# Reordering the feature, root and offset work of the second layer, and the gated products of the sixth, in a twelve-layer perceiver kernel

**Trace summary.** One profiled execution on the slowest core, in us unless ns is written; L12 is line 12 of the kernel. 1 busy time (PEld: TensorE's weight loads), 2 busy tenths in 40 slices (PEclk: granted clock), 3 DMA queues, 4 the chain that ended last, 5 costly groups with the idle time before them and its releaser, 6 DMA issues.

```text
span 3149.6 us, 70662 instructions
## 1 busy us (share of the span) xinstructions
PE 2851.0 (91%) x27313; PEld 1833.8 (58%) x27313; DVE 1733.2 (55%) x5660; ACT 1316.0 (42%) x3568; POOL 682.2 (22%) x1519
## 2 busy tenths in 40 slices
PE   8999987877889987998679997879999999999898
PEld 7888874555457765566456774534444444444465
DVE  5777766665246666757846665843333333333544
ACT  4655553432258862237538884411111121121221
POOL 2444440000047750004205662100000000000000
PEclk9999999998999997988769998989999999999999
DMA  5111110000011210031001113030000000000000
GB/s 130 48 48 45 47 36 2 2 2 2 4 47 46 48 41 3 5 108 57 6 22 52 40 33 139 2 132 1 1 1 1 1 1 1 1 1 1 1 1 14
DMA packets 125908, 92.25 MB, mean 29 GB/s; under 512 B 41027, under 2 KB 122566, under 8 KB 124230
## 3 DMA queue, kind: packets, MB, share of 16 engines
q1 hardware_dynamic: 125574, 87.74, 9.8%
HBM read 84.02 MB, written 3.67 MB: 28 GB/s over the span
## 4 chain that ended last, share of the span: by engine, by line
PE 53%; DVE 7%; issue 5%; POOL 4%; ACT 2%; DVEq 2%; POOLq 1%; ACTq 0%
PE banks L3306 24%; POOL probs L1208 3%; PE banks L918 2%; PE banks L3722 2%; PE banks L3713 2%; PE banks L3711 2%; PE banks L1650 2%; PE banks L899 1%; POOLq L1209 1%; PE banks L927 1%; PE banks L3367 1%; PE banks L886 1%; PE banks L1888 1%; PE banks L3361 1%; PE banks L1879 1%
## 5 line engine op out<-in xcount | busy, mean ns | idle before, releaser
L1008 ACT ACTIVATE probs<-probs,nbias 128x257 f32<-128x257 f32 x512 | 254.8, 507 | 0.1
L1208 POOL TENSOR_SCALAR probs<-probs,rinv 128x257 f32<-128x257 f32 x512 | 237.1, 483 | 28.5 <-DVE rinv L1102 25.1
L3306 PE MATMUL banks<-Wn,hT 128*64 128x512 f32 x1024 | 226.7, 595 | 0.0
L3306 PE MATMUL banks<-Wz,hT 128*64 128x256 f32 x2048 | 226.4, 379 | 0.0
L3306 PE MATMUL banks<-Wr,hT 128*64 128x512 f32 x1024 | 225.2, 592 | 0.0
L3572 POOL COPY rb<-hT 128x512 f32<-128x512 f32 x32 | 35.8, 1118 | 823.5 <-ACT hT L3379 798.4
L3306 PEld LDWEIGHTS banks<-Wz,hT 128*64 128x64 f32 x2048 | 147.1, 137 | 87.6 <-issue 18.3
L3546 DVE TENSOR_TENSOR pr<-hb,banks 128x512 f32<-128x512 f32 x32 | 22.0, 688 | 297.6 <-PE banks L3361 297.6
L712 POOL TENSOR_SCALAR probs<-probs,rinv 128x257 f32<-128x257 f32 x256 | 120.2, 483 | 207.6 <-DVE rinv L652 207.0
L3306 PEld LDWEIGHTS banks<-Wr,hT 128*64 128x64 f32 x1024 | 73.7, 137 | 132.4 <-issue 127.8
L3306 PEld LDWEIGHTS banks<-Wn,hT 128*64 128x64 f32 x1024 | 70.8, 137 | 132.8 <-issue 129.5
(11 more groups left out here) (630 smaller groups left out, 6463.8 us busy)
## 6 DMA issues: line engine op xcount, KB each, us to landing
kvT<-in_ctx_T SPq DMA_DIRECT2D x192, 128.5 KB
kv<-in_ctx SPq DMA_DIRECT2D x64, 128.0 KB
kv<-in_ctx SPq DMA_DIRECT2D x32, 256.0 KB
W<-in_L_ffn_W_T SPq DMA_DIRECT2D x2, 2048.0 KB
Wr<-in_L_ffn_w_hh_T SPq DMA_DIRECT2D x1, 4096.0 KB
Wn<-in_L_ffn_w_hh_T SPq DMA_DIRECT2D x1, 4096.0 KB
Wz<-in_L_ffn_w_hh_T SPq DMA_DIRECT2D x1, 4096.0 KB
v_last<-v_last SPq DMA_DIRECT2D x192, 8.0 KB, 1.6
```

The source lines that it names most:

```text
L1008: i = e.activation(s, s, ACT.Exp, bias=self.nbias[v][:, r:r + 1], scale=self.scale, accum_out=self.rows_sum[v][:, r:r + 1])
L1208: e.tensor_scalar(s, s, self.rinv[v][:, r:r + 1], 1.0, ALU.mult, ALU.mult)
L3306: mm = e.matmul(self.bank[b][hf * BATCH:(hf + 1) * BATCH, 0:n], lhs, rhs, start=start, stop=stop, tile_position=(0, hf * BATCH))
```

**Old kernel.**

| | us |
|---|---|
| median of three runs | 3151.24 (3150.47 to 3157.19) |
| the profiled execution's own time | 3151.34 |
| its span | 3149.6 |
| TensorE busy | 2851.0 (91%) |
| VectorE busy | 1733.2 (55%) |
| ScalarE busy | 1316.0 (42%) |
| GpSimd busy | 682.2 (22%) |

**Task.**

```python
# second layer, x = x + L0_attn(layernorm(x))
q, k, v = src @ Wq + bq, src @ Wk + bk, src @ Wv + bv        # 16 heads of 64
Q, K = elu(q) + 1.0, elu(k) + 1.0
o = Q (K^T v) / (Q . sum(K) + EPS)                           # within each batch
x = _layer_norm(src + o @ Wo + bo, g1, be1)
y = gelu(x @ W1 + b1) @ W2 + b2
return _layer_norm(x + y, g2, be2)

# sixth layer, x = x + L1_ffn(layernorm(x))
inh = sigmoid(x @ Wr / temperature)                          # 8 experts
w = exp(-abs(inh - 1/e) / 0.1) * in_zone;  fb = exp(-abs(inh - 1/e) / 0.3)
w = where(w.sum() < 1e-8, fb of its two largest, normalised, w);  w = w / max(w.sum(), 1e-8)
h = silu(x @ Wg[e]) * (x @ Wu[e])
out = sum over e of w[e] * (h @ Wd[e])
```

**Change tried.** Second layer: in the first run, odd chunks use banks 4 and 5, and the exponentials get four buffers, so that a chunk waits for the one two before it. Within the rounds VectorE makes a chunk of features before it adds values and projections, not after. The last transpose of a round goes to the values' bank and waits for other things. ScalarE does chunk 6's exponentials around the root of the norm, moves the ReLU of chunks 5 and 6, and loads the tables of the root and of Gelu by one-element activations at chosen places. The offsets be1 and b2 are summed once, and be2 is added to the residual stream, both by GpSimd; VectorE's second norm has six parts in place of eight steps with those adds.

Sixth layer: the gated products of the first four pairs stand between the steps of the routing, the expert outputs have four banks (4, 5, 7, 6) in place of two, and the additions run up to four pairs behind and catch up two at a time.

The core of the diff:

```diff
-        self.ex = [sb("ex", [P, R4]) for _ in range(2)]
+        self.ex = [sb("ex", [P, R4]) for _ in range(4)]
+    def feature_bank(self, r, c, t):
+        return self.bank[t if r or c % 2 == 0 else 4 + t]
     def features(self, e, r, c):
-            self.feature_ready.wait_ge(e, f + t - 1)
-            e.matmul(self.bank[t][:, :], ...
+            self.feature_ready.wait_ge(e, f + t - (1 if r else 3))
+            e.matmul(self.feature_bank(r, c, t)[:, :], ...
+    def turns_bank(self, s, n):
+        return self.bank[self.VALUES if (s, n) == (3, 1) else self.TURNS]
     def project(self, e, r, s, n):
-        self.oT_ready.wait_ge(e, 8 * r + 2 * s + n)
+        if (s, n) == (3, 1):
+            self.values_ready.wait_ge(e, 8 * r + 8)
+        else:
+            self.oT_ready.wait_ge(e, 8 * r + 2 * s + n)
     def turn_x1(self, e, r):
-        self.values_ready.wait_ge(e, 8 * r + 8)
+        self.oT_ready.wait_ge(e, 8 * r + 8)
     def act(self, e):
             if more:
-                self.exp_features(e, r + 1, 5)
+                self.exp_feature(e, r + 1, 5, 0)
+                self.exp_feature(e, r + 1, 5, 1)
             self.take_turned(e, r, 3, 0)
+            if more:
+                self.relu_key(e, r + 1, 5)
             self.take_turned(e, r, 3, 1)
+            self.load_table(e, ACT.Sqrt)
+            self.norm.act(e)
             if more:
-                self.exp_features(e, r + 1, 6)
-            self.norm.act(e)
-            if r == 3:
+                self.exp_feature(e, r + 1, 6, 0)
+            else:
                 for q in range(3):
                     self.next_root(e, q)
...
             e.activation(self.x1T[:, :], self.bank[self.VALUES][:, :], ACT.Identity, ...
+            if more:
+                self.exp_feature(e, r + 1, 6, 1)
+                self.relu_key(e, r + 1, 6)
+            self.load_table(e, ACT.Gelu)
+    def load_table(self, e, function):
+        e.activation(self.warm[:, :], self.prog.ones[:, 0:1], function)
+    def exp_feature(self, e, r, c, t):
+        f, b = 16 * r + 2 * c + t, (self.bq, self.bk)[t]
+        self.feature_mm.wait_ge(e, f + 1)
+        self.feature_ready.wait_ge(e, f - 3)
+        e.activation(self.ex[2 * (c % 2) + t][:, :], self.feature_bank(r, c, t)[:, :], ACT.Exp, bias=b[:, c:c + 1])...
+    def relu_key(self, e, r, c):
+        self.feature_exp.wait_ge(e, 16 * r + 2 * c + 2)
+        bank = self.feature_bank(r, c, 1)
+        e.activation(bank[:, :], bank[:, :], ACT.Relu, bias=self.bk[:, c:c + 1])...
     def dve(self, e):
                 if u < 7:
                     self.within_batch(e, r, u + 1)
+                if more and u - 1 in self.CHUNK_AT:
+                    self.make_features(e, r + 1, self.CHUNK_AT[u - 1])
                 if s < 3:
                     self.add_values(e, r, s + 1, j)
                 if j == 1 and s:
                     self.add_y(e, r, s - 1)
-                if more and u - 1 in self.CHUNK_AT:
-                    self.make_features(e, r + 1, self.CHUNK_AT[u - 1])
...
-            e.tensor_tensor(four(self.s1), four(self.s1), row4(self.be1), ALU.add)
+            e.tensor_tensor(four(self.s1), four(self.s1), row4(self.be1_b2), ALU.add)
     def second_norm(self, e, r, part):
-        if part == 0:
-            e.tensor_tensor(four(self.s2), four(self.s2), row4(self.b2), ALU.add)
-        if part == 4:
-            e.tensor_tensor(four(self.s2), four(self.s2), row4(self.be2), ALU.add)
-        if part == 5:
+        if part == 4:
+            self.x_offset.wait_ge(e, r + 1)
             e.tensor_tensor(x, x, self.s2[:, :], ALU.add)
     def pool(self, e):
+        e.tensor_tensor(self.be1_b2[:, :], self.be1[:, :], self.b2[:, :], ALU.add)...
+            e.tensor_tensor(x, x, row4(self.be2), ALU.add).then_inc(self.x_offset.up(), 1)

 class L1Ffn(Stage):
+    DOWN = (4, 5, 7, 6)
     def pe(self, e):
-                self.x_done.wait_ge(e, n - 1)
+                self.x_done.wait_ge(e, n - 3)
+                if self.DOWN[n % 4] == 6:
+                    self.inh_ready.wait_ge(e, 1)
-                    i = e.matmul(bank[4 + z]...
+                    i = e.matmul(bank[self.DOWN[n % 4]]...
     def dve(self, e):
-        for _ in range(2):
+        for first in (0, 2):
             RD("top", "left", ALU.max)
+            self.gate_dve(e, first)
             ...
             TT("pick", "pick", "key", ALU.add)
+            self.gate_dve(e, first + 1)
...
-        for n in range(N + 1):
-            ...
+        done, N = 0, E * (NT // 4)
+        for n in range(4, N):
+            self.gate_dve(e, n)
+            while done < n and done < 2 * (n - 3):
+                self.add_dve(e, done)
+                done += 1
+        self.add_dve(e, N - 1)
```

More of the change, by code:

```diff
@@ L40 @@
     "pick_ready": "diag_ready", "logit_ready": "bo_added", "logit_mm": "scored", "gated_ready": "nbias_ready", "gate_ready": "A_ready",
-    "ga_ready": "inverted",
+    "ga_ready": "inverted", "k_added": "bias_products", "k_rot": "diag_ready",
 }
@@ L1296, in __init__ @@
         self.hT = sb("hT", [P, 4 * R4])
+        self.be1_b2, self.warm = sb("be1_b2", [P, P]), sb("warm", [P, 1])
         self.norm_signals()
         self.norm = Norm4(self, 2 * N)
+        self.be1_b2_ready, self.x_offset = sig("be1_b2_ready", 1), sig("x_offset", N)
         self.feature_mm, self.feature_exp, self.key_relu = sig("feature_mm", 16 * N), sig("feature_exp", 16 * N), sig("key_relu", 8 * N)
@@ L1352, in features @@
             self.n_yT.wait_ge(e, 4)
-            self.feature_ready.wait_ge(e, f + t - 1)
-            e.matmul(self.bank[t][:, :], W[:, c * P:(c + 1) * P], self.prog.yT[:, r * R4:(r + 1) * R4],
+            self.feature_ready.wait_ge(e, f + t - (1 if r else 3))
+            e.matmul(self.feature_bank(r, c, t)[:, :], W[:, c * P:(c + 1) * P], self.prog.yT[:, r * R4:(r + 1) * R4],
                      start=True, stop=True).then_inc(self.feature_mm.up(), 1)
@@ L1398, in project @@
         self.n_yT.wait_ge(e, 4)
-        self.oT_ready.wait_ge(e, 8 * r + 2 * s + n)
+        if (s, n) == (3, 1):
+            self.values_ready.wait_ge(e, 8 * r + 8)
+        else:
+            self.oT_ready.wait_ge(e, 8 * r + 2 * s + n)
         for q in range(4):
-            i = e.transpose(self.bank[self.TURNS][:, q * P:(q + 1) * P], self.o_tok[s % 2][:, (4 * n + q) * P:(4 * n + q + 1) * P], self.prog.ident[:, :])
+            i = e.transpose(self.turns_bank(s, n)[:, q * P:(q + 1) * P], self.o_tok[s % 2][:, (4 * n + q) * P:(4 * n + q + 1) * P], self.prog.ident[:, :])
         i.then_inc(self.o_turned.up(), 1)
@@ L1474, in take_turned @@
         self.onto_mm.wait_ge(e, 4 * r + s - 1)
-        e.copy(self.oT[s % 2][:, n * 512:(n + 1) * 512], self.bank[self.TURNS][:, :]).then_inc(self.oT_ready.up(), 1)
+        e.copy(self.oT[s % 2][:, n * 512:(n + 1) * 512], self.turns_bank(s, n)[:, :]).then_inc(self.oT_ready.up(), 1)
+    def load_table(self, e, function):
+        e.activation(self.warm[:, :], self.prog.ones[:, 0:1], function)
     def exp_features(self, e, r, c):
[L1478 to L1485, removed]
+        self.exp_feature(e, r, c, 0)
+        self.exp_feature(e, r, c, 1)
+        self.relu_key(e, r, c)
+    def exp_feature(self, e, r, c, t):
+        f, b = 16 * r + 2 * c + t, (self.bq, self.bk)[t]
+        self.feature_mm.wait_ge(e, f + 1)
+        self.feature_ready.wait_ge(e, f - 3)
+        e.activation(self.ex[2 * (c % 2) + t][:, :], self.feature_bank(r, c, t)[:, :], ACT.Exp, bias=b[:, c:c + 1]).then_inc(self.feature_exp.up(), 1)
+    def relu_key(self, e, r, c):
+        self.feature_exp.wait_ge(e, 16 * r + 2 * c + 2)
+        bank = self.feature_bank(r, c, 1)
+        e.activation(bank[:, :], bank[:, :], ACT.Relu, bias=self.bk[:, c:c + 1]).then_inc(self.key_relu.up(), 1)
     def dve(self, e):
@@ L1526, in dve @@
             e.drain()
-            e.tensor_tensor(four(self.s1), four(self.s1), row4(self.be1), ALU.add)
+            self.be1_b2_ready.wait_ge(e, 1)
+            e.tensor_tensor(four(self.s1), four(self.s1), row4(self.be1_b2), ALU.add)
             e.drain()
@@ L1533, in dve @@
             e.drain()
-        for part in range(7):
+        for part in range(6):
             self.second_norm(e, self.ROUNDS - 1, part)
@@ L1547, in second_norm @@
         if part == 4:
-            e.tensor_tensor(four(self.s2), four(self.s2), row4(self.be2), ALU.add)
-        if part == 5:
+            self.x_offset.wait_ge(e, r + 1)
             e.tensor_tensor(x, x, self.s2[:, :], ALU.add)
-        if part == 6 and r < 3:
+        if part == 5 and r < 3:
             self.next_statistics(e, r)
@@ L1556, in make_features @@
         for t in range(2):
-            f, bank = 16 * r + 2 * c + t, self.bank[t]
+            f, bank = 16 * r + 2 * c + t, self.feature_bank(r, c, t)
             self.weight_mm.wait_ge(e, 8 * (r - 1))
@@ L1564, in make_features @@
                 self.key_relu.wait_ge(e, 8 * r + c + 1)
```

(37 more changed lines are left out.)

**Outcome.** Run time went down by 1.7%.

The changed kernel takes 3098.62 us (median of four runs, 3094.68 to 3110.30) beside 3152.59 us for the kernel before (four runs): a ratio of 0.9833 with a 95% interval of 0.9819 to 0.9848, 54 us faster.

A forecast was written before the change was run, and what follows sets the result against it. No engine was taken as full where the change acts: TensorE idles behind short chains through ScalarE and VectorE. The second layer's 30 us and the sixth's 7 sum to 37; with a little lost to new waits, 3116 us, range 3102 to 3132.

The forecast's parts named there:

- The order within the rounds: Second layer's rounds: making features earlier on VectorE gives back some 4 of 17 us of TensorE's waiting, since additions are delayed.
- The round's end: Ends of the second layer's rounds: earlier root 9 us, MLP products less at half clock 4, transposes in another bank 3.
- the root: Second layer's norm: its 9.9 us wait for the root, behind chunk 6's exponentials and a table load, loses about 9.
- the MLP's clock: Second layer: less idle time ahead of the MLP may spare TensorE part of its half-clock products, 4 us.
- the transposes: Second layer: the transpose in another bank gives about 3 us over four rounds.
- the dropped additions: Second layer's last norm: additions dropped from VectorE give 1.5 us.
- The first run: Second layer's first features: second pair of banks cuts the chunk period from 3.46 to some 2.2 us, 9 us in all.
- The offsets: Second layer's last norm: additions of offsets dropped from VectorE, 1.5 us.
- The sixth layer: Four gated pairs move ahead into the routing, 10.4 us, and lengthen it by 2.8 us: 7 us gained.
- The way to a slower kernel: Fifteen woven chunks: VectorE waits some 2.7 us each for exponentials, 40 us cancel the gain, 3155 us; chance of slower 0.03.

**Why the prediction was wrong: the order on VectorE was sized at 4 us and gave 18.**

The direction was right, and time went at every place that the prediction named. One of its reasons was wrong, that later additions would take back most of what VectorE's new order gives, and the part of TensorE's clock was put too low.

**The order within the rounds: 4 us forecast, 18 measured; this is the step that failed.** In rounds 0 to 2 of the second layer the next round's features are made between a round's products, in the stretch from its first product of values to its last projection. The prediction saw that TensorE waited some 17 us there for query features, and granted only 4 of them to making the features earlier, "since it delays the additions behind them". With VectorE's order changed alone the kernel took 3138.29 us beside 3156.61, 18.3 us less, and the three stretches lost 17.7 us; with the order alone put back in the changed kernel the time was 3118.08 us, 15.5 us given back. This is the main cause of the difference between forecast and result: beyond the 4 us forecast, 12 to 14 of its 17 us. In each of those three stretches TensorE's wait for query features went from 5.7 to 0.3 us with the order alone. The delay that was set against it cost next to nothing: in round 0's stretch no product on TensorE waited for the values or the projection that VectorE added later, and one weight load waited 0.2 us.

The prediction had taken VectorE's time ahead of the features as work that only changes places. A part of it was idle time: VectorE stood for up to 2.01 us at the addition of a projection that TensorE was still working out, while the first exponential of the chunk was ready. In round 0's stretch 4.3 us went that way, and 2.8 us in each of the next two rounds; with the features first this wait is gone in rounds 0 and 1 of the kernel with the order alone changed. Its wait for the values' product fell as well, from 4.5 to 2.5 us in round 0 and from 5.1 to 3.3 in round 1.

The Trainium skill, "TensorE: Matmul & The Clock Gate", says under "Architectural detail: the array is 16× 32×32, not 1× 128×128" that ScalarE's and VectorE's queues are strictly first in, first out. The trace before agrees: the chunk's first exponential ended at 543.37 us and its ReLU at 544.91, VectorE was idle until 545.32, and nothing that stood behind the addition began.

**The round's end: 16 us forecast (9 for the root, 4 for the MLP's clock, 3 for the transposes), 25.6 measured alone; the clock is the term that was too small.** With ScalarE's order at a round's end and the last transposes changed alone, the kernel took 3129.08 us beside 3154.66, 25.6 us less by the medians, 19 to 30 us by the 95% interval. The stretches from a round's last projection to the next round's first product of values, or to the layer's end, lost 20.0 us together. Of these, 8.6 us are the root that comes earlier, as forecast: TensorE's idle time ahead of the transposes of the norm's result fell from 4.42, 4.78 and 4.42 us in rounds 0 to 2 to 1.71, 2.05 and 1.23. The other 11.4 us are busy time of TensorE in these stretches, at a granted clock of 0.70 to 0.84 before and 0.85 to 1.00 with the change; the MLP's first products alone, in rounds 0 to 2, took 6.76, 6.49 and 6.08 us before and 5.40, 3.70 and 3.70 with it. The forecast had 4 us for that. The transposes came near their 3 us: TensorE's idle time around the last ones fell from 1.47 and 0.68 us to 1.38 in each of rounds 0 to 2, and the rest of the rounds was 3.3 us shorter than in an execution with an untouched second layer at the same clock of 1.00. In the changed kernel itself the clock over the ends was 0.77 to 1.00, TensorE's busy time in them fell by 6.8 us only, and they lost 16.4 us, near the 17.5 that the forecast gives with the dropped additions.

**The first run: 9 us forecast, 11.9 in the trace, 12.9 with that part alone.** The mechanism was right: with two pairs of banks the period was to fall to VectorE's three passes, some 2.2 us, and it fell to 2.03 us, which is the spacing of these passes, with no wait of VectorE between them. The early chunks had also been slower than the 3.46 us that the forecast used: the second period before was 4.40 us, with products of about twice the usual length.

**The offsets: 1.5 us forecast at the last norm,** and with the offsets alone, in one run, the layer's end was 1.45 us shorter, too little to be seen in the whole.

**The sixth layer: 7 us forecast, 8.1 in its stretch, 11.0 with that layer alone changed.** But the whole was then only 3 us faster (2 to 8 us by the interval). In the changed kernel the eighth layer, which nobody touched, took 9.3 us more, with TensorE's granted clock at 0.50 over its first 40 us in place of 0.76. The stretch ahead of the second layer's first product, untouched as well, was 5.5 us shorter in that execution. Such shifts in the other layers make 5.6 us, the difference between the 62.2 us that the two layers lost and the 56.6 us of the span.

**The way to a slower kernel,** VectorE waiting for exponentials in each chunk, did not come: in round 0's stretch of the changed kernel it waited 0.2 us for an exponential and 0.4 us for a ReLU.

The parts do not add up exactly: alone the order, the round's end, the first run and the sixth layer gave 18.3, 25.6, 12.9 and 3 us, 59.8 together, and the whole gave 54. Untouched stretches vary by several us between executions, so this difference says nothing about how the parts act on each other.

**What to carry to other kernels.**

When two engines wait for each other in turn, look at what the waiting engine could have done meanwhile: if a step whose inputs are ready stands behind one that waits for a fresh product, swapping the two removes a wait on both engines, and the swapped step's delay costs only what some engine is seen to wait for. Before setting a cost against such a gain, split the time ahead of the late step into busy and idle; idle time moves for nothing. And where TensorE falls idle ahead of a long group of products, price the group at both levels of the clock: here, in three rounds, 2.7 to 3.2 us less of waiting came with products 1.4 to 2.8 us shorter.

**What the runs showed of the hardware that was not expected.**

TensorE's clock did not follow from the wait just before it. With the round's end alone changed, the MLP's first products took 3.70 us in round 1, behind transposes that TensorE had reached after 2.05 us of idling, and 5.40 us in round 0, where it had been 1.71 us. In the eighth layer of the changed kernel the granted clock stood at 0.50 for 40 us while TensorE was busy for 38.77 of them. The Trainium skill, "TensorE: Matmul & The Clock Gate", section "What's actually happening", says that activity releases the throttle; that stretch does not agree, and no run here shows why.

A change of ScalarE's table cost 1.28 us here: with the round's end alone changed, a load began at 549.16 us, 0.02 us behind the copy before it, and the next activation at 550.45, 0.01 us behind the load. The Trainium skill, "ScalarE: Activation LUTs", section "What ACT_TABLE_LOAD costs", gives the same 1283 ns for the load, but 2.66 us for a switch with a drain; the trace shows no such drain.
